# Gate and up products of the last expert layer on 64 array rows each, even experts below and odd experts above

## The chip, the cores and the metric

The kernel runs on one core of a Trainium2 chip. The metric is the device time of one execution in microseconds; three runs of the kernel before gave 1570.0, 1572.08 and 1585.93 us, with a median of 1572.08 us. TensorE is called PE below, its weight loads PEld, VectorE DVE, ScalarE ACT, GpSimd POOL and SyncE SP, as in the profile.

## What is computed

A small language-model tower of four layers over 8 sequences of 256 tokens, each token a row of 64 numbers. Each layer has an attention and a feed-forward part. The change touches the feed-forward part of the last layer, which is a mixture of 8 experts with the 2 best taken:

```python
x = x + y @ wo.T
flat = _rmsnorm(x, ln2_w).reshape(-1, Cx)
probs = jax.nn.softmax(flat @ router_w.T, axis=-1)
tp, ti = jax.lax.top_k(probs, TOPK)
tp = tp / (jnp.sum(tp, axis=-1, keepdims=True) + 1e-09)
weights = jnp.sum(tp[..., None] * jax.nn.one_hot(ti, NE, dtype=flat.dtype), axis=1)
for e in range(NE):
    hh = jax.nn.silu(flat @ w1[e].T) * (flat @ w3[e].T)
    out = out + weights[:, e:e + 1] * (hh @ w2[e].T)
return x + out.reshape(Bx, Tx, Cx)
```

The inner width of an expert is 170, so its gate (`w1`) and up (`w3`) products together have 340 columns, over a contraction of 64.

## The kernel before

The program is written by hand for each engine, with semaphores between them; each engine's order is the order of its code. After a setup (tables, masks, edge counts) every engine runs a loop of four passes. A pass takes two sequences, called chains c = 0 and 1, through all four layers; a chain's 256 tokens are two tiles t of 128. No load from memory happens inside the loop: the weights lie in packs (`pack_late...`) that SP loads at the start.

The stage of the change, at the end of a pass, goes like this:

- DVE squares and sums the rows `x3`, POOL raises the sum to the power -1/2 (L312, `rstd`), and DVE multiplies the rows by it into `xc`, both tiles of a chain in one instruction (L1442).
- `features` on PE (L423, `turn` on L359) turns the two 128x64 tiles of a chain into 64 rows of 256 tokens; `features` on ACT (L770, L775) copies them into rows 0 to 63 of `xT`. Rows 64 to 127 of `xT` were set once: row 64 is one, the others are zero.
- `project` on PE (L431, matmul on L355) forms the 8 router logits from `xT`. `wide(...)` gives a weight with all 128 rows; POOL has zeroed the rows 64 to 127 of these packs (L298) before SP loads them. So the router and the experts run with a contraction of 128, half of it zeros.
- DVE's `route` (L1105), `shift`, and L1448 to L1467 make the two weights per token in `prob`, with one exponential on ACT.
- Meanwhile PE runs the gate and up products (L731 to L737): for x = 0 to 15 (tile x // 8, expert x % 8) and both chains, one matmul of 340 columns into one of three banks in turn. From x = 3 on it waits until DVE is done with the bank's former content (`f4_h`).
- ACT takes tanh of the gate half (L906). DVE makes `(tanh + 1) * gate` for both chains (L1475), then `up * prob * that` for both (L1479), which writes `hid` and raises `f4_h`.
- After the last `f4_h` PE turns `hid` (22 transposes for each tile, L748) and multiplies it with `L3_w2` (44 matmul records for each tile, L758); DVE adds the result to `h`, and the pass ends.

A float32 matmul shows in the trace as two records with a weight load each; a transpose shows as one. The weights `w1` and `w3` are scaled by `ln2_w` once in the setup, by one DVE instruction over 64 rows of 2720 columns (L1017). A place of the program that already has the form that the change uses is the second layer's expert part: `norm_rows` with `xd` as its target (L1082 to L1084) writes each row twice side by side, and `features(..., P)` (L663, L873) turns this into 128 rows, `xT2`, in which rows 64 to 127 repeat rows 0 to 63.

Of the kernel before, what the change touches and what calls it, by code (L numbers as in the profile page):

```python
# [20 lines left out]
P = 128  # L21
D = 64
# [23 lines left out]
def build(nc, dram, out, cols):  # L46
    with ExitStack() as ctx:
# [10 lines left out]
        packs, padded = {}, {}  # L58
        for name, (arr, width) in cols["packs"].items():

            whole = sb("pack_" + name, [P if name in PADDED + ("early64",) else arr, width])
            packs[name] = whole[0:arr, :]
            padded[name] = whole
            if name == "early64":
                h_all = whole[:, 0:2 * SEQS * D].rearrange("p (t d) -> p t d", d=D)
# [45 lines left out]
        ktab = sb("ktab", [8, 8, D])  # L111
        score_tab = sb("score_tab", [P, 8, D])
        vblk = sb("vblk", [P, 4, 2, 9])
        ln1w = w("ln1")
        ln2w = w("ln2")

# [156 lines left out]
        @block.sync  # L273
        def _(sp):
            sp.dma_start(edges_i, dram["edges"]).then_inc(early, 16)
            sp.dma_start(ids_bc_i, dram["ids"].rearrange("(a n) -> a n", a=1).to_broadcast([D, SEQS * T])
                         ).then_inc(early, 16)
            sp.dma_start(ids_tok_i[:], dram["ids_tok"]).then_inc(early, 16)
            sp.dma_start(vecs[:], dram["vecs"].rearrange("(a v) d -> a v d", a=1).to_broadcast([P, 7, D])
                         ).then_inc(early, 16)  # L280
            for name in ("early128", "early64", "early65"):
                sp.dma_start(packs[name], dram[name]).then_inc(early, 16)
            sp.wait_ge(padding, len(PADDED))
            for name in cols["packs"]:
                if not name.startswith("early"):
                    sp.dma_start(packs[name], dram[name]).then_inc(late, 16)
            sp.wait_ge(opened, PASSES)
            sp.dma_start(out.rearrange("(t p) d -> p t d", p=P), h_all).then_inc(stored, 16)
            sp.wait_ge(stored, 16)

        EARLY = 16 * 7
        LATE = 16 * sum(not n.startswith("early") for n in cols["packs"])


        @block.gpsimd
# [57 lines left out]
        def _(pe):  # L353
# [140 lines left out]
            with pe.Fori(0, PASSES) as i:  # L494
# [230 lines left out]
                          lambda s, c, e, kt_: kk[c][:, kt_, 96 + 16 * s:112 + 16 * s], 2, False, causal, 16)  # L725
                features("L3_attn_out", [att[c][:, :, 0:D] for c in CH])
                project(TURN["L3_attn_out"], xT, wide("L3_wo"))
                features("L3_moe_in", xc)
                project(TURN["L3_moe_in"], xT, wide("L3_router"))
                w13 = wide("L3_w13").rearrange("p (e f) -> p e f", e=8)  # L730
                for x in range(16):  # L731
                    t, e = x // 8, x % 8
                    for c in CH:
                        if x >= 3:
                            pe.wait_ge(f4_h, nth(x - 3, c))
                        mm(bank(c, MOE_BANK[x % 3])[:, 0:2 * HIDDEN3], xT[c][:, t * P:(t + 1) * P],
                           w13[:, e, :]).then_inc(f4_gu, 1)  # L737
                for t in TILES:
                    for part in range(3):
                        for c in CH:  # L740
# [23 lines left out]
        def _(act):  # L764
# [43 lines left out]
            with act.Fori(0, PASSES) as i:  # L808
# [87 lines left out]
                    last.then_inc(qk_ready, 1)  # L896
                attention(STEP["L3f"], 2, 2, False, lambda s, c, e, t: 0.25)
                features("L3_attn_out")
                features("L3_moe_in")
                logits_exp(2, 8)  # L900
                for x in range(16):
                    for c in CH:
# [20 lines left out]
        def _(dve):  # L923
# [90 lines left out]
            setup.done(v.tensor_copy(sel_b[:], w("sel8").rearrange("p (a b) -> p a b", a=4)))  # L1014
            setup.done(v.tensor_scalar(w("L3_wqkv"), w("L3_wqkv"), ln1w[:, 0:1], None, ALU.mult))
            setup.done(v.tensor_scalar(w("L3_router"), w("L3_router"), ln2w[:, 0:1], None, ALU.mult))
            setup.done(v.tensor_scalar(w("L3_w13"), w("L3_w13"), ln2w[:, 0:1], None, ALU.mult))  # L1017
            dve.wait_ge(tabmm, 8)
            setup.done(v.tensor_copy(score_tab[0:D].rearrange("p a b -> p (a b)"), ps[0:D, 5, :]))
            setup.after()  # L1020
# [17 lines left out]
            with dve.Fori(0, PASSES) as i:  # L1038
# [400 lines left out]
                inverse_root("L3_rms2", 1e-6)  # L1439
                for c in CH:  # L1440
                    rooted("L3_rms2", c)
                    v.tensor_tensor(xc[c][:], x3[c][:], bcast(rstd[c][:, 0:2], D), ALU.mult).then_inc(rows_ready, 1)  # L1442
                route(8, 8, 2)
                shift(8)

# [158 lines left out]
```

## Time and profile before

| | |
|---|---|
| median of three runs | 1572.08 us |
| span of the profiled execution | 1573.1 us |
| time around that span | the profile shows none |
| mean granted TensorE clock | 0.821 |
| PE busy | 1232.7 us (78%) |
| PEld busy | 959.1 us (61%) |
| DVE busy | 832.4 us (53%) |
| ACT busy | 542.7 us (34%) |
| POOL busy | 161.3 us (10%) |

The profile is of one execution. The busy times are over the whole span and overlap one another; a matmul's record also holds the time that its result takes to come out, so records of one engine can overlap. The granted clock is the share of TensorE's full 2.4 GHz that the chip allowed: 0.5 is 1.2 GHz, 1.0 is 2.4 GHz, and values between are means over a stretch. The chain of waits is the sequence of work that ended last, each piece followed back to what released it.

### The profile page before, as it was taken

How to read it: one execution, taken by the hardware profiler on the slowest of the kernel's cores; microseconds unless marked ns; L12 is line 12 of the kernel's file. 1: busy time of each engine (PE TensorE's matmuls, PEld its weight loads, DVE VectorE, ACT ScalarE, POOL GpSimd, SP SyncE). 2: the span in 40 equal slices, each digit the busy share in tenths (PEclk: the TensorE clock that was granted, in tenths of full speed). 3: DMA queues.
4: the chain of work that ended last, by engine and by line, in shares of the span. 5: the costliest groups of instructions: out<-in, count | busy, mean ns of one | idle time of the engine just before them, and what ended most of it. 6: DMA issues, size and time to landing. Idle time of an engine off the chain costs nothing.

```text
span 1573.1 us, 20111 instructions
## 1 busy us (share of the span) xinstructions
PE 1232.7 (78%) x7273; PEld 959.1 (61%) x7273; DVE 832.4 (53%) x2968; ACT 542.7 (34%) x1427; POOL 161.3 (10%) x159
## 2 busy tenths in 40 slices
PE   2777879885886969877796878987597787988688
PEld 2546759653664848754564757954365675965366
DVE  4865487235446378433364558533463548833435
ACT  0012258211432328420441327721342224822143
POOL 1000050001000041000000023000100005000100
PEclk9877989867796979968787898977787798986769
DMA  7000000000000000000000000000000000000000
GB/s 165 1 1 1 1 1 1 1 1 0 1 2 1 1 0 2 1 1 0 1 1 2 1 1 1 1 1 1 1 1 2 1 1 1 1 1 1 0 1 14
DMA packets 3447, 8.36 MB, mean 5 GB/s; under 512 B 2498, under 2 KB 2819, under 8 KB 3020
## 3 DMA queue, kind: packets, MB, share of 16 engines
q1 hardware_dynamic: 3340, 6.99, 1.9%
q8 instruction: 60, 0.98, 0.3%
q14 instruction: 47, 0.39, 0.1%
HBM read 6.46 MB, written 0.52 MB: 4 GB/s over the span
## 4 chain that ended last, share of the span: by engine, by line
PE 64%; DVE 25%; issue 4%; ACT 3%; POOL 3%; DMA 1%; DVEq 0%; SPq 0%; POOLq 0%
PE ps L355 49%; PE ps L359 15%; POOL rstd L312 3%; DVE sm L1475 2%; ACT pr L800 2%; DVE parts L1048 1%; DVE qT L1479 1%; DVE mx L1155 1%; DVE att L1479 1%; DVE att L1268 1%; DVE qT L963 1%; DMA pack_early<-in_early 1%; DVE xn L1084 1%; DVE qT L961 1%; DVE kk L1287 1%
## 5 line engine op out<-in xcount | busy, mean ns | idle before, releaser
L355 PE MATMUL ps<-pack_late,xT 128*128 128x340 f32 (+6 forms) x608 | 197.8, 489 | 5.3 <-DVE sm L1270 5.1
L312 POOL TENSOR_TENSOR rstd<-st,half 128x2 f32<-128x2 f32 x96 | 68.1, 725 | 1256.8 <-DVE st L1055 1107.4
L355 PEld LDWEIGHTS ps<-pack_late,xT 128*128 128x128 f32 (+1 forms) x608 | 129.5, 261 | 70.8 <-issue 32.9
L800 ACT ACTIVATE pr<-zb,nb,exs 128x128 f32<-128x128 f32 (+1 forms) x256 | 136.9, 536 | 33.1 <-DVE nb L1161 33.1
L775 ACT ACTIVATE xT<-ps 64x256 f32<-64x256 f32 (+1 forms) x80 | 30.3, 378 | 309.8 <-PE ps L359 309.6
L355 PE MATMUL ps<-zT,pack_late 128*64 128x128 f32 x1024 | 125.0, 276 | 0.0
L1243 DVE TENSOR_TENSOR zb<-xn,prob 128x512 f32<-128x512 f32 x128 | 82.0, 687 | 79.9 <-PE ps L359 79.4
L355 PEld LDWEIGHTS ps<-zT,pack_late 128*64 128x64 f32 x1024 | 110.5, 137 | 10.7 <-issue 9.4
L355 PE MATMUL ps<-vv,prT 128*128 128x64 f32 x880 | 113.7, 283 | 0.0
L823 ACT ACTIVATE zT<-ps 128x512 f32<-128x512 f32 x128 | 70.3, 594 | 119.3 <-PE ps L359 119.3
L355 PEld LDWEIGHTS ps<-vv,prT 128*128 128x128 f32 x880 | 110.9, 203 | 0.5
L355 PE MATMUL ps<-kT,qT 128*128 128x128 f32 (+1 forms) x512 | 105.5, 355 | 1.6 <-DVE nb L1161 1.5
L359 PE MATMUL ps<-pack_early,xn 128*64 128x128 f32 x80 | 24.5, 408 | 104.2 <-DVE xn L1084 103.9
L359 PE MATMUL ps<-pack_early,pr 128*128 128x128 f32 x536 | 83.8, 285 | 18.7 <-ACT pr L800 15.9
L359 PE MATMUL ps<-pack_early,att 128*128 128x128 f32 (+3 forms) x456 | 69.6, 305 | 36.6 <-POOL att L325 16.5
L359 PE MATMUL ps<-pack_early,zb 128*128 128x128 f32 x512 | 75.9, 297 | 20.0 <-DVE zb L1243 20.0
L359 PEld LDWEIGHTS ps<-pack_early,att 128*128 128x128 f32 (+3 forms) x456 | 55.1, 152 | 52.3 <-POOL att L325 20.8
L359 PEld LDWEIGHTS ps<-pack_early,pr 128*128 128x128 f32 x536 | 62.9, 146 | 38.1 <-ACT pr L800 25.3
L355 PEld LDWEIGHTS ps<-kT,qT 128*128 128x128 f32 x512 | 79.5, 207 | 9.9 <-DVE nb L1161 3.1
L1151 DVE TENSOR_TENSOR zb<-ps,pack_early 128x256 f32<-128x256 f32 (+1 forms) x128 | 65.3, 552 | 35.3 <-PE ps L355 34.5
L359 PEld LDWEIGHTS ps<-pack_early,zb 128*128 128x128 f32 x512 | 61.0, 151 | 30.4 <-DVE zb L1243 20.8
L359 PEld LDWEIGHTS ps<-pack_early,xn 128*64 128x64 f32 x80 | 7.2, 138 | 118.3 <-DVE xn L1084 118.3
(271 smaller groups left out, 2139.3 us busy)
## 6 DMA issues: line engine op xcount, KB each, us to landing
pack_late<-in_late SPq DMA_DIRECT2D x1, 2752.0 KB
pack_late<-in_late SPq DMA_DIRECT2D x1, 1116.5 KB
pack_early<-in_early SPq DMA_DIRECT2D x1, 704.5 KB
pack_early<-in_early SPq DMA_DIRECT2D x1, 544.0 KB
att<-in_ids SPq DMA_DIRECT2D x1, 512.0 KB
tower_out<-pack_early SPq DMA_DIRECT2D x1, 512.0 KB, 3.9
vecs<-in_vecs SPq DMA_DIRECT2D x1, 224.0 KB
pack_late<-in_late SPq DMA_DIRECT2D x1, 186.9 KB
```

The lines of the kernel that those rows point to most:

```text
L312: nc.gpsimd.tensor_tensor(rstd[c][:, 0:2], st[c][:, 2, 0:2], half[:, 0:1].to_broadcast([P, 2]), ALU.pow).then_inc(rstd_ready, 1)
L355: return nc.tensor.matmul(o, l, r, start=start, stop=stop, **k)
L359: return nc.tensor.transpose(o, i, ident[0:k, 0:k])
L775: a(dst, bank(c, 3)[0:width, 0:T], ACT.Copy).then_inc(feat_ready, 1)
L800: last = a(pr[c][:, x:x + wd], src, ACT.Exp, bias=nb[c][:, 2 * t + e:2 * t + e + 1], scale=scale(s, c, e, t), accum_out=rs[c][:, s % 2, 2 ...
L823: a(zT[x % 2][c][:], bank(c, x % 2), ACT.Copy).then_inc(zT_ready, 1)
L961: v.tensor_scalar(hot_src[:, half_, u, :], iota_b[:], edges[:, 0, bass.ds(i * 16 + (half_ * 8 + u), 1)], None, ALU.is_equal)
L963: last = v.tensor_scalar(hot_dst[:, half_, u, :], iota_b[:], edges[:, 1, bass.ds(i * 16 + (half_ * 8 + u), 1)], None, ALU.is_equal)
L1151: last[c] = done(v.tensor_tensor(room[t], scored[t], bcast_heads(masks[t], heads), ALU.add))
L1243: v.tensor_tensor(zb[x % 2][c][:], bcast_heads(xn[c][:, t, :], 8), bcast(prob[c][:, t, 8 * k8:8 * k8 + 8], D), ALU.mult).then_inc(z_ready, 1)
L1475: last[c] = done(v.scalar_tensor_tensor(th[c][:, x % 3, :], th[c][:, x % 3, :], 1.0, bank(c, MOE_BANK[x % 3])[:, 0:HIDDEN3], ALU.add, ALU. ...
L1479: v.scalar_tensor_tensor(hid[t][c][:, e * HIDDEN3:(e + 1) * HIDDEN3], bank(c, MOE_BANK[x % 3])[:, HIDDEN3:2 * HIDDEN3], prob[c][:, t, e:e ...
```

## The change

The weights `w1` and `w3` leave the pack and get a tile of their own, `w13`, of 128 rows: rows 0 to 63 hold the experts 0, 2, 4, 6 and rows 64 to 127 the experts 1, 3, 5, 7. They are loaded by two DMAs of 64 rows each, and the two scale vectors are loaded twice into `ln_twice`. DVE writes each row twice side by side into `xd`, so that the transposes give `xT2` with the 64 features in both halves. An expert's matmul then takes the 64 rows of its own half from both operands; the router takes the lower 64 rows. The order of the matmuls and the waits stay as they were.

```diff
+            if name == "late64":
+                width = cols["pieces"]["L3_w13"][1]
             whole = sb("pack_" + name, [P if name in PADDED + ("early64",) else arr, width])
...
+        w13 = sb("w13", [P, 4, 2 * HIDDEN3])
+        ln_twice = sb("ln_twice", [P, 2])
...
-                if not name.startswith("early"):
+                if name == "late64":
+                    at, to = cols["pieces"]["L3_w13"][1:3]
+                    sp.dma_start(packs[name], dram[name][:, 0:at]).then_inc(late, 16)
+                    experts = dram[name][:, at:at + to].rearrange("p (j a f) -> p j a f", j=4, a=2)
+                    at = cols["pieces"]["ln1"][1]
+                    for half_ in range(2):
+                        r = slice(D * half_, D * half_ + D)
+                        sp.dma_start(w13[r, :, :], experts[:, :, half_, :]).then_inc(late, 16)
+                        sp.dma_start(ln_twice[r, :], dram[name][:, at:at + 2]).then_inc(late, 16)
+                elif not name.startswith("early"):
...
-                features("L3_moe_in", xc)
-                project(TURN["L3_moe_in"], xT, wide("L3_router"))
-                w13 = wide("L3_w13").rearrange("p (e f) -> p e f", e=8)
+                features("L3_moe_in", [xd[c][:].rearrange("p t a d -> p t (a d)") for c in CH], P)
+                project(TURN["L3_moe_in"], xT2, w("L3_router"))
...
-                        mm(bank(c, MOE_BANK[x % 3])[:, 0:2 * HIDDEN3], xT[c][:, t * P:(t + 1) * P],
-                           w13[:, e, :]).then_inc(f4_gu, 1)
+                        r = slice(D * (e % 2), D * (e % 2) + D)
+                        mm(bank(c, MOE_BANK[x % 3])[:, 0:2 * HIDDEN3], xT2[c][r, t * P:(t + 1) * P],
+                           w13[r, e // 2, :]).then_inc(f4_gu, 1)
...
-                features("L3_moe_in")
+                features("L3_moe_in", P)
...
-            setup.done(v.tensor_scalar(w("L3_w13"), w("L3_w13"), ln2w[:, 0:1], None, ALU.mult))
+            setup.done(v.tensor_scalar(w13[:], w13[:], ln_twice[:, 1:2], None, ALU.mult))
...
-                    v.tensor_tensor(xc[c][:], x3[c][:], bcast(rstd[c][:, 0:2], D), ALU.mult).then_inc(rows_ready, 1)
+                    for t in TILES:
+                        q = v.tensor_scalar(xd[c][:, t], bcast_heads(x3[c][:, t, :], 2), rstd[c][:, t:t + 1], None, ALU.mult)
+                    q.then_inc(rows_ready, 1)
```

On PE, before, from the transposes of the normalized rows (`xc0`, `xc1`: chains 0 and 1) to the first gate and up products, whose moving weights lie in the pack `pack_late64` and whose stationary features are `xT0` and `xT1`:

```order
L359 MATMUL ps<-pack_early128,xc0 64x128 x2
L359 MATMUL ps<-pack_early128,xc1 64x128 x2
L355 MATMUL ps<-pack_late64,xT0 128x8 x2
L355 MATMUL ps<-pack_late64,xT1 128x8 x2
L355 MATMUL ps<-pack_late64,xT0 128x340
L355 MATMUL ps<-pack_late64,xT1 128x340
```

The same place on PE in the change, where `xd` holds the doubled rows, `xT20` and `xT21` are the 128-row features of chains 0 and 1, and `w13` the experts in two halves:

```order
L372 MATMUL ps<-pack_early128,xd0 128x128 x2
L372 MATMUL ps<-pack_early128,xd1 128x128 x2
L368 MATMUL ps<-pack_late64,xT20 128x8 x2
L368 MATMUL ps<-pack_late64,xT21 128x8 x2
L368 MATMUL ps<-w13,xT20 128x340
L368 MATMUL ps<-w13,xT21 128x340
```

No matmul changes its place: the last two rows come 16 times, the first pair on the lower rows (expert 0), the second on the upper (expert 1), and so on, chain 0 ahead of chain 1 each time. The transposes give 128 rows in place of 64.

On DVE, before, from the variance of the normalization to the router's logits (`lg0`, `lg1`):

```order
L1070 TENSOR_SCALAR st0<-st0 128x2
L1070 TENSOR_SCALAR st1<-st1 128x2
L1442 TENSOR_TENSOR xc0<-x30,rstd0 128x128
L1442 TENSOR_TENSOR xc1<-x31,rstd1 128x128
L1111 COPY lg0<-ps 128x2x8
```

The same place on DVE in the change:

```order
L1083 TENSOR_SCALAR st0<-st0 128x2
L1083 TENSOR_SCALAR st1<-st1 128x2
L1456 TENSOR_SCALAR xd0<-x30,rstd0 128x128 x2
L1456 TENSOR_SCALAR xd1<-x31,rstd1 128x128 x2
L1124 COPY lg0<-ps 128x2x8
```

A chain's two tiles take two instructions of 128 columns each, where one instruction of 128 columns took both.

## Rows read from the trace of the kernel before

**Rows 1.** The page: the span, and the granted clock in 40 slices.

```profile
span 1573.1 us, 20111 instructions
...
PEclk9877989867796979968787898977787798986769
```

**Rows 2.** The chain of waits, last pass: start us, us, what.

```profile
1529.21 7.77 PE ps L355 x20
...
1538.29 0.54 DVE sm L1475 x2
1538.83 0.61 DVE att L1479 x2
...
1552.57 0.32 DVE qT L1479
```

**Rows 3.** Windows: stretch, engines' busy us (records), granted clock PEclk, DMA share, GB/s.

```profile
1531.10:1535.90 4.80, 4.80 (x9) 2.82 (x9) 4.45 (x40) 1.39 (x6) 0.00 (x0) 0.50 0.01 2
1535.90:1552.90 17.00, 15.96 (x56) 10.22 (x54) 16.73 (x59) 8.84 (x29) 0.00 (x0) 1.00 0.00 0
1552.90:1567.80 14.90, 14.75 (x132) 14.61 (x132) 1.05 (x5) 5.83 (x16) 0.00 (x0) 1.00 0.00 1
...
1163.80:1180.80 17.00, 16.98 (x60) 10.90 (x58) 16.91 (x65) 9.07 (x29) 0.00 (x0) 1.00 0.00 0
```

**Rows 4.** Timeline of ACT, tanh, third and last pass: start, us, [idle before <-releaser].

```profile
1163.29 0.31 ACT L906 ACTIVATE sm<-ps 128x170 f32<-128x170 f32 x1 [0.41 <-PE ps L355]
...
1533.39 0.31 ACT L906 ACTIVATE sm<-ps 128x170 f32<-128x170 f32 x1 [0.41 <-PE ps L355]
1534.53 0.31 ACT L906 ACTIVATE sm<-ps 128x170 f32<-128x170 f32 x1 [0.82 <-PE ps L355]
```

**Rows 5.** Timeline of the weight loads of the gate and up products, last pass.

```profile
1531.45 0.34 PEld L355 LDWEIGHTS ps<-pack_late,xT 128*128 128x128 f32 x1 [0.23 <-issue]
1532.02 0.34 PEld L355 LDWEIGHTS ps<-pack_late,xT 128*128 128x128 f32 x1 [0.23 <-issue]
```

**Rows 6.** Timeline, last pass, from the root to the features of the experts.

```profile
1526.84 1.36 POOL L312 TENSOR_TENSOR rstd<-st,half 128x2 f32<-128x2 f32 x2 [30.72 <-DVE st L1070]
...
1528.58 0.18 PEld L359 LDWEIGHTS ps<-pack_early,xc 128*64 128x64 f32 x2 [0.48 <-DVE xc L1442]
...
1529.25 0.38 ACT L775 ACTIVATE xT<-ps 64x256 f32<-64x256 f32 x1 [0.29 <-PE ps L359]
```

**Rows 7.** Timeline, last pass, the same steps in the second layer, which doubles rows.

```profile
1436.01 1.37 POOL L312 TENSOR_TENSOR rstd<-st,half 128x2 f32<-128x2 f32 x2 [21.03 <-DVE st L1055]
...
1438.07 0.29 PEld L359 LDWEIGHTS ps<-pack_early,xd 128*128 128x128 f32 x2 [0.38 <-DVE xd L1084]
...
1438.80 0.38 ACT L775 ACTIVATE xT<-ps 128x256 f32<-128x256 f32 x1 [0.29 <-PE ps L359]
```

**Rows 8.** Windows, last pass, of stretches with few and with many 64-row matmuls.

```profile
1419.84:1423.26 3.42, 2.66 (x22) 2.21 (x22) 2.12 (x12) 1.00 (x2) 0.00 (x0) 1.00 0.00 0
1423.26:1430.08 6.82, 6.30 (x19) 3.35 (x19) 1.58 (x6) 1.95 (x8) 0.00 (x0) 0.50 0.00 0
...
1303.80:1310.60 6.80, 3.96 (x17) 1.94 (x16) 6.80 (x12) 2.77 (x6) 2.41 (x2) 1.00 0.00 0
```

**Rows 9.** Timeline of PE in the stretches of rows 8; 64*128 is rows by columns.

```profile
1304.93 1.98 PE L355 MATMUL ps<-pack_late,xT 128*128 128x512 f32 x4 [1.06 <-DVE sm L1270]
...
1419.77 2.07 PE L355 MATMUL ps<-pack_late,pT 64*128 64x64 f32 x16
...
1425.16 1.22 PE L355 MATMUL ps<-pT 64*128 64x256 f32 x2
```

**Rows 10.** Timeline of DVE, end of the setup: scaling of weights.

```profile
92.56 0.27 DVE L1015 TENSOR_SCALAR pack_late<-pack_late 64x128 f32<-64x128 f32 x1
...
92.89 1.62 DVE L1017 TENSOR_SCALAR pack_late<-pack_late 64x2720 f32<-64x2720 f32 x1
```

More of the change, by code:

```diff
@@ L291, in build @@
         EARLY = 16 * 7
-        LATE = 16 * sum(not n.startswith("early") for n in cols["packs"])
+        LATE = 16 * (4 + sum(not n.startswith("early") for n in cols["packs"]))
         @block.gpsimd
```

## The prediction

> **What bounds the kernel now.** The page comes first: a span of 1573.1 us and a granted clock that moves between its two levels all through the span [rows 1]. So each stage has to be read at the level that it runs at, and the stage of the change most of all. The chain of waits of the last pass comes next [rows 2]: from 1529.21 us, 7.77 us of the chain lie on PE (router, then gate and up products); after that it lies on DVE, in pairs of 0.54 and 0.61 us, 1.15 us for one expert of both chains, until the last `f4_h` at 1552.57 + 0.32 = 1552.89 us. The windows show why it changes sides [rows 3]: until 1535.90 the clock is 0.50 (1.2 GHz), from there on 1.00 (2.4 GHz). At the low level PE is the slow one: tanh follows each matmul, and its starts are 1.14 us apart (1533.39, 1534.53) [rows 4], while the weight loads, two to a matmul, come every 0.57 us [rows 5]. One expert of both chains is four such slots, 2.27 us, twice the 1.15 us of DVE. At the high level a slot is half, the four take 1.13 us, and PE and DVE run level. So this stage stays at DVE's pace only because the clock rises early in it. The first product began two matmuls ahead of 1533.39, at 1533.39 - 2 x 1.133 = 1531.1 us, and the clock rose 4.8 us later; in the third pass the same reckoning gives 1163.29 - 2.27 = 1161.0 us and a clock of 1.00 from 1163.80 [rows 3, 4], 2.8 us later. In both passes PE had done nothing but full-height (128-row) matmuls in between.
>
> **What half-height matmuls do to the clock.** This decides the case, and the trace has such matmuls in the second layer [rows 8, 9]. From 1419.84 to 1423.26 us PE was busy for 2.66 of 3.42 us, 16 of its 22 records with 64 rows, at 1.00; then the clock fell. From 1423.26 to 1430.08 it was busy for 6.30 of 6.82 us, most of it with 64-row matmuls, and the clock stayed at 0.50 to the end. Against that, from 1303.80 to 1310.60, with full-height matmuls, PE was busy for 3.96 of 6.80 us and the clock stayed at 1.00; and in rows 3 it rose behind 4.80 us of full-height ones. So a nearly closed row of 64-row matmuls did not raise the clock here, where a row of full-height ones did.
>
> The Trainium skill (TensorE: Matmul & The Clock Gate, What's actually happening) puts the clock down to how busy TensorE has been recently; read as time busy, it would raise the clock here as before, which is the first rival below. The rows just named speak against that reading.
>
> **The change part by part, in one pass.**
> Features: DVE now takes two instructions for a chain in place of one, and the transposes load 128 columns in place of 64. The second layer has this form already. There the second chain's root ends at 1436.01 + 1.37 = 1437.38 us, its transposes start at 1438.07 and its copy on ACT at 1438.80, 1.42 us after the root [rows 7]; here it is 1526.84 + 1.36 = 1528.20 to 1529.25, 1.05 us [rows 6]. Both are at 0.50, and both lie on the chain. Added: 0.37 us, so the first product starts at 1531.1 + 0.4 = 1531.5 us. ACT's copy stays at 0.38 us, and the router keeps its number of matmuls.
>
> Gate and up products: 32 matmuls of 340 columns remain, 64 slots of 0.57 us at the low clock. What is new is that two neighbours can use different rows. The trace of before has no two matmuls on disjoint rows, so I bound this from both sides. One end is no overlap, four slots for one expert of both chains, 2.27 us. The other is a perfect one, two slots, 1.13 us. The nearest rows show a weight load of 0.34 us inside a slot of 0.57 us in which a matmul streams [rows 5]: the array does take two things at once. But the order puts chain 0 ahead of chain 1 on the same rows, and only then comes the other half. If starts stay in program order, only the last slot of one expert and the first of the next can run together: of four slots one is hidden, three are left, 1.70 us. I take three. In two of these three slots half of the array still stands idle, so I expect the clock to stay at 0.50 as in rows 8, through the whole stage. DVE then no longer sets the pace (1.15 us), and the last product ends at 1531.5 + 16 x 1.70 + 0.57 = 1559.3 us. Behind it come tanh 0.31, DVE 0.33 and 0.61 and the hand-overs, 1.3 us: `f4_h` is complete at 1560.6 us, 7.7 us later than now.
>
> Behind the stage: 22 transposes and 44 matmul records for each tile, 14.9 us, run at 1.00 today [rows 3]. They are full-height, so the clock should rise under them, but, as above, only 2.8 to 4.8 us after they begin, and what runs until then takes twice its time: a loss of 1.4 to 2.4 us; I take 2.0. The next pass begins behind a drain and DVE work in any case.
>
> The sum of a pass is +7.7 + 2.0 = +9.7 us, with 0.4 of features in it; four passes, +38.8 us.
>
> Setup: DVE's scaling runs over 1360 columns in place of 2720. The row of 128 columns takes 0.27 us, the one of 2720 takes 1.62 us [rows 10], which is 0.52 ns for a column; 1360 columns come to 0.91 us. It lies on the chain: -0.7 us, once. POOL's smaller memset lets SP issue the late loads sooner, and four more DMAs follow; DVE comes to its wait for these loads at the end of the setup, right ahead of 92.56 us, so I cost them at nothing. Without that cover it would be an issue time each, some 2 us once.
>
> The total is +38.8 - 0.7 = +38 us. The span is 1573.1 us, 1.0 us above the median of the runs, and the profile shows no time around it; the difference is added to the median: 1572.1 + 38 = 1610 us.
>
> **The rivals.**
> *The clock rises as before* (not slower). This needs a clock that follows time busy, or matmuls that overlap so well that both halves are full. Then DVE sets the pace as now. Four passes cost 4 x 0.37 = +1.5 us for features, the setup gives back 0.7, and tanh may come up to 0.4 us sooner in each pass while the clock is still low. That makes 1571 to 1573 us. For it speaks that both halves of the array are used in turn; against it rows 8, and the order of the chains, which allows one overlap in four slots. It decides as soon as one expert of both chains takes under DVE's 1.15 us.
>
> The Trainium skill (TensorEngine Tiling (Array Packing), Key Properties) says that different tiles run weight loads and matmuls in parallel. By that, three slots is the least that this order allows, and four is too many; no run so far shows it.
>
> *No overlap at all.* If matmuls on disjoint rows run one after the other, the slots stay at four, with half of the array idle in every one, and the clock surely stays low: 32 x 1.133 = 36.3 us, so `f4_h` is complete at 1531.5 + 36.3 + 1.3 = 1569.1 us, +16.2 us, with the stage behind it +18.2 us. Four passes and the setup: +72 us, 1644 us. For it speaks that no row of before shows two matmuls at once; against it only that the weight loads do run beside them.
>
> *In between:* the clock rises in some passes or late in the stage, some 1580 to 1600 us.
>
> **How the numbers follow.** Three slots at the low clock: 0.60, 1610 us, its own range 1598 (nothing lost behind the stage, 4 x 7.7 - 0.7 = +30, and a little less delay) to 1620 (2.4 us behind it and overlaps that miss by a tenth of a slot). No overlap: 0.22, 1644 us, up to 1650. As before: 0.14. In between: 0.04. Both slow cases together hold 0.82, so the range is 1592 to 1650 us. A measurement of this kernel can tell about 1% from no change, 16 us here. Faster by over 1% would need more than the first rival can give: 0.03. Within 1% is most of the first rival: 0.12. Slower by over 1% is the rest: 0.85.
>
> **What would show it.** Right: the granted clock stays at 0.50 from the first gate and up product to the transposes of `hid`, in every pass; the 340-column matmuls come in a rhythm of 1.70 us for one expert of both chains, with two of them starting together once in four; the chain of waits lies on PE through the stage; the last `f4_h` comes some 7.7 us later in a pass; the transposes behind it start at the low clock. Wrong in its main step: a clock of 1.00 in the stage and pairs of 1.15 us on DVE. Wrong in the overlap alone: the clock at 0.50 and a rhythm of 2.27 us. The features' 0.4 us and the setup's 0.7 us can be read by themselves from the same rows as here.

## The result and the profile after

The changed kernel took 1602.5 us (median of four runs, 1591.05 to 1612.56) beside 1577.4 us for the kernel before on the same chip: a ratio of 1.0152, 95% interval 1.010 to 1.0204. It is slower, and the time lies in the range that was forecast, but the rise of 25 us is two thirds of the 38 us forecast, and it does not have the reason forecast. Ratios and their intervals are of the fast runs alone, here and below, so a ratio need not be the quotient of the medians beside it. The profiled execution of the change took 1612.56 us around a span of 1610.5 us, the longest of the four; its span is 37.4 us above that of before. The page answers to [rows 1]:

```profile
span 1610.5 us, 20123 instructions
...
PE 1269.1 (79%) x7273; PEld 992.8 (62%) x7273; DVE 831.1 (52%) x2976; ACT 542.6 (34%) x1427; POOL 158.9 (10%) x159
...
PEclk9977999765685989857676799976567797995868
```

PE has as many records as before and is busy 36 us longer, all other engines do what they did: PE ran more of its work at the low clock (mean 0.79, before 0.821). The chain of waits of the last pass, as [rows 2]:

```profile
1563.01 0.71 POOL rstd L325
...
1565.63 8.95 PE ps L368 x26
...
1575.24 0.61 DVE att L1494 x2
1575.85 0.48 DVE sm L1490 x2
...
1588.28 0.31 DVE qT L1494
1588.60 0.04 issue
1588.64 4.29 PE ps L372 x22
1592.93 4.86 PE ps L368 x44
```

The stage did not become PE's. As before it goes over to DVE, in pairs of 0.48 + 0.61 = 1.09 us (before 1.15 us). From the root to the last `f4_h` it takes 1588.59 - 1563.01 = 25.6 us; before it was 1552.89 - 1526.84 = 26.05 us. So the changed stage got half a microsecond shorter (in the third pass half a microsecond longer, as the kernel before had an early rise of the clock there). What got longer lies behind it, in the transposes of `hid`. The same piece of before's chain:

```profile
1552.93 2.62 PE ps L359 x22
1555.56 4.86 PE ps L355 x44
```

4.29 us in place of 2.62 us. The windows say why, as [rows 3]:

```profile
1567.29:1575.49 8.20, 8.20 (x24) 5.21 (x25) 7.38 (x51) 2.70 (x11) 0.00 (x0) 0.50 0.00 1
1575.49:1588.60 13.11, 11.30 (x44) 6.79 (x41) 13.11 (x50) 7.01 (x23) 0.00 (x0) 1.00 0.00 0
1588.60:1605.07 16.47, 16.42 (x132) 16.26 (x132) 0.98 (x4) 6.29 (x16) 0.00 (x0) 0.90 0.00 1
```

The clock rose 8.2 us after the first product's first record. In the kernel before that record starts at 1530.74 us, a little ahead of the 1531.1 us reckoned in the prediction, so the rise there came 5.2 us after it. In the change the clock stayed up to the stage's end and fell once behind it, under the transposes. In the 8.2 us at 0.50 PE began 24 of the 64 records; one after the other, at 0.57 us a slot, it could be 14. So two products run at once. The first rows of PE, and of ACT as in [rows 4], show how:

```profile
1567.29 1.50 PE L368 MATMUL ps<-w,xT 64*128 64x340 f32 x4
```

```profile
1569.24 0.29 ACT L919 ACTIVATE sm<-ps 128x170 f32<-128x170 f32 x1
1569.94 0.72 ACT L919 ACTIVATE sm<-ps 128x170 f32<-128x170 f32 x3 [0.40 <-PE ps L368]
```

Four records, two whole products, lie within 1.50 us; one after the other, the fourth alone would start 3 x 0.57 = 1.70 us behind the first. The records do not name the rows. But in program order the second product uses the same rows as the first with other weights, and the next one on the other rows is the third. ACT's tanh bear out that it is the third that ran beside the first, ahead of the second: one tanh, then a wait, then three at once. Had the second run beside the first, two would have been ready together. So ACT learned of the products in program order, though they did not start in it. Of the first products only those of x = 2 ran alone, because x = 3 had to wait for its bank.

The features and the setup, as [rows 6, 10]:

```profile
1563.01 1.36 POOL L325 TENSOR_TENSOR rstd<-st,half 128x2 f32<-128x2 f32 x2 [30.73 <-DVE st L1083]
...
1565.67 0.38 ACT L788 ACTIVATE xT<-ps 128x256 f32<-128x256 f32 x1 [0.28 <-PE ps L372]
```

```profile
89.34 0.91 DVE L1030 TENSOR_SCALAR w<-w,ln_twice 128x1360 f32<-128x1360 f32 x1
```

From the end of the second root to the second copy it is now 1565.67 - 1564.37 = 1.30 us (before 1.05 us): +0.25 us. The scaling takes 0.91 us in place of 1.62 us.

All of this is +1.2 us in the last pass, from the copy of the last attention's features to the last copy of the pass (41.54 us, before 40.34 us). The first two passes add as much and the third 2.2 us, so it is about 6 us in four passes. The span grew by 37.4 us. Cut at the starts of ACT's feature copies (L775, in the change L788), the two spans stand like this (us, four passes added up; the last row ends in the last pass with that pass's last copy; differences are of the unrounded sums):

| part of the pass | before | after | difference |
|---|---|---|---|
| up to the first of these copies | 119.8 | 116.8 | -3.0 |
| first attention's output to the second layer's expert features | 681.2 | 682.3 | +1.1 |
| from there to the last attention's output ("the stretch") | 508.0 | 533.6 | +25.6 |
| from there to the features of the changed stage | 21.7 | 22.6 | +1.0 |
| from there to the first copy of the next pass | 232.8 | 245.5 | +12.7 |

The -3.0 us of the setup hold the scaling's 0.7 us; the rest varies by itself (three kernels below with the old setup, `delay`, `delay_double` and `delay_mid`, were 1.4 to 5.4 us early at the same place). Two thirds of the loss lie in the stretch, which has no edit in it. Its windows, pass by pass, of the kernel before and then of the change (columns as in [rows 3]):

```profile
289.89:417.24 127.35, 97.47 (x438) 66.16 (x438) 48.87 (x223) 32.09 (x96) 8.68 (x12) 0.71 0.00 1
658.53:785.88 127.35, 97.45 (x438) 66.14 (x438) 48.88 (x223) 32.09 (x96) 8.68 (x12) 0.71 0.00 1
1027.05:1153.06 126.01, 95.12 (x438) 64.62 (x438) 48.88 (x223) 32.02 (x96) 8.68 (x12) 0.74 0.00 1
1395.90:1523.17 127.27, 97.39 (x438) 66.12 (x438) 48.87 (x223) 32.09 (x97) 8.67 (x12) 0.71 0.00 1
```

```profile
287.48:422.90 135.42, 106.22 (x438) 73.78 (x438) 48.78 (x222) 32.14 (x97) 8.67 (x12) 0.65 0.00 1
669.78:805.22 135.44, 106.23 (x438) 73.81 (x438) 48.77 (x222) 32.14 (x96) 8.67 (x12) 0.65 0.00 1
1052.12:1187.55 135.43, 106.21 (x438) 73.84 (x438) 48.78 (x222) 32.13 (x96) 8.67 (x12) 0.65 0.00 1
1432.01:1559.34 127.33, 97.43 (x438) 66.17 (x438) 48.90 (x223) 32.09 (x96) 8.67 (x12) 0.71 0.00 1
```

Read the record counts first: 438 records of PE and 48.8 to 48.9 us of DVE in all eight. Only the clock differs, 0.65 against 0.71 to 0.74, and with it 8 to 9 us. The fourth pass of the change runs this stretch as the kernel before does, to 0.1 us, though the same products preceded it. And the first pass is 8.1 us longer although its stretch lies ahead of the first product of the changed stage: these 8.1 of the 25.6 us cannot come from the changed stage.

The 2.2 us ahead of the stretch show what goes with its length. First the kernel before, first pass; then the change, first and fourth pass:

```profile
287.69:289.89 2.20, 0.41 (x2) 0.14 (x2) 1.40 (x10) 0.00 (x1) 1.36 (x2) 1.00 0.02 4
```

```profile
285.28:287.48 2.20, 0.64 (x3) 0.20 (x3) 1.33 (x7) 0.00 (x1) 1.36 (x2) 0.50 0.02 4
1429.80:1432.01 2.21, 0.41 (x2) 0.14 (x2) 1.40 (x11) 0.00 (x0) 1.36 (x2) 1.00 0.02 4
```

Where the clock is still up when the stretch begins, it is short; where the clock has fallen some 2.2 us ahead of it, it is long. The start of the next pass tells the same (first pass, from the end of `L3_w2` to the first feature copy, before and after):

```profile
461.76:488.09 26.33, 17.00 (x83) 11.25 (x82) 11.20 (x23) 4.17 (x5) 0.00 (x0) 0.74 0.01 2
```

```profile
468.62:499.18 30.56, 20.64 (x83) 14.49 (x82) 11.37 (x25) 4.17 (x5) 0.00 (x0) 0.63 0.01 2
```

The theory taken to the chip: the change costs a pass about 1.2 us by itself; the rest comes from untouched stages that meet another clock because a pass reaches them at another moment. The rival: the half-height products themselves, by what they do to the clock, are felt in the stages behind.

### The profile page after: what moved, and what is told of

The parts are those of the page before. It is cut to its first block, busy times and chain, and to the rows that moved or that the text cites. A ratio compares the mean times of both kernels' runs of the same rounds, so it can differ in the third digit from the quotient of the medians.

```text
span 1610.5 us, 20123 instructions
## 1 busy us (share of the span) xinstructions
PE 1269.1 (79%) x7273; PEld 992.8 (62%) x7273; DVE 831.1 (52%) x2976; ACT 542.6 (34%) x1427; POOL 158.9 (10%) x159
## 4 chain that ended last, share of the span: by engine, by line
PE 67%; DVE 23%; issue 4%; POOL 3%; ACT 2%; DMA 1%; DVEq 0%; SPq 0%; POOLq 0%
PE ps L368 51%; PE ps L372 16%; POOL rstd L325 2%; ACT pr L813 2%; DVE sm L1490 2%; DVE parts L1061 1%; DVE qT L1494 1%; DVE mx L1168 1%; DVE att L1281 1%; DVE qT L976 1%; DVE xn L1097 1%; DVE att L1494 1%; DVE qT L974 1%; DMA pack_early<-in_early 1%; DVE kk L1300 1%
## 5 line engine op out<-in xcount | busy, mean ns | idle before, releaser
L788 ACT ACTIVATE xT<-ps 64x256 f32<-64x256 f32 (+1 forms) x80 | 30.3, 379 | 333.5 <-PE ps L372 333.3
L368 PE MATMUL ps<-zT,pack_late 128*64 128x128 f32 x1024 | 127.2, 279 | 0.0
L368 PE MATMUL ps<-pack_late,xT 128*128 128x64 f32 (+4 forms) x352 | 119.5, 502 | 4.7 <-DVE sm L1283 4.5
L368 PEld LDWEIGHTS ps<-vv,prT 128*128 128x128 f32 x880 | 114.4, 208 | 0.3
L372 PE MATMUL ps<-pack_early,att 128*128 128x128 f32 (+3 forms) x456 | 76.0, 326 | 40.0 <-POOL att L338 16.5
L368 PEld LDWEIGHTS ps<-pack_late,xT 128*128 128x128 f32 (+1 forms) x352 | 78.6, 304 | 45.5 <-issue 28.2
L368 PE MATMUL ps<-kT,qT 128*128 128x128 f32 (+1 forms) x512 | 101.4, 344 | 3.9 <-DVE nb L1174 3.7
L372 PE MATMUL ps<-pack_early,pr 128*128 128x128 f32 x536 | 87.7, 296 | 16.8 <-ACT pr L813 14.2
L372 PEld LDWEIGHTS ps<-pack_early,att 128*128 128x128 f32 (+3 forms) x456 | 61.3, 164 | 56.6 <-POOL att L338 20.7
L372 PEld LDWEIGHTS ps<-pack_early,pr 128*128 128x128 f32 x536 | 66.6, 153 | 37.0 <-ACT pr L813 25.1
L368 PEld LDWEIGHTS ps<-kT,qT 128*128 128x128 f32 x512 | 76.1, 199 | 11.3 <-DVE nb L1174 5.3
```

What stands on the lines that cost most here:

```text
L368: return nc.tensor.matmul(o, l, r, start=start, stop=stop, **k)
L372: return nc.tensor.transpose(o, i, ident[0:k, 0:k])
L788: a(dst, bank(c, 3)[0:width, 0:T], ACT.Copy).then_inc(feat_ready, 1)
```

## The experiments

Ratios are to the kernel before, run on the same chip beside each.

**Full-height products (`full_rows`).**

```diff
-                        r = slice(D * (e % 2), D * (e % 2) + D)
+                        r = slice(0, P)
```

> The changed kernel with everything kept (doubled rows, four more loads, shorter scaling) but the products over all 128 rows: each product then sums an even and an odd expert. Theory: the half height alone delays the rise of the clock in the stage (8.2 us after the first product, before the change 4.8 us), and a fall behind it costs the 22 transposes 1.7 us; the rest of the loss is a clock that falls otherwise in stages that were not touched, because a pass comes later against it. With full height the clock should rise about 5 us after the first product, the DVE pairs be 1.15 us, the transposes take 2.6 us again, and the time be that of the kernel before plus 4 x 0.38 - 0.7 = +1 us: 1572 to 1584 us beside 1577, passes of 368 to 371 us. Rival: the 0.38 us of the doubled features is enough by itself to shift the clock in the other stages: the stage reads as before, but the time is 1590 us or more and passes last near 382 us.

Measured: 1574.35 us beside 1571.41 us, 1.0002 (0.9974 to 1.0031). In the profile the clock rose 4.7 to 6.1 us after the first product and the DVE pairs were back. So doubled rows, more loads and the shorter scaling cost nothing that can be measured, and without the half height the loss is not there. But in this profiled execution, the longest of twelve (1588 us), the stretch took 133.8 us in two passes, the first and the third, without one half-height product in the expert stage. The first two passes:

```profile
288.53:422.35 133.82, 104.00 (x438) 70.74 (x438) 48.85 (x222) 32.09 (x96) 8.66 (x12) 0.67 0.00 1
664.92:792.30 127.38, 97.47 (x438) 66.16 (x438) 48.94 (x223) 32.04 (x96) 8.67 (x12) 0.72 0.00 1
```

**One half only (`lower_rows`).**

```diff
-                        r = slice(D * (e % 2), D * (e % 2) + D)
+                        r = slice(0, D)
```

> The changed kernel with every product on the lower 64 rows, so that no two can lie on different rows; odd experts then use the weights of the even ones. Theory: the halves run side by side in the change, and this is what lets the clock rise at all; without it one expert of both chains takes four slots of 0.57 us, 2.27 us, the clock stays at 0.50 through the stage, the last f4_h comes about 15 us later in a pass than in the change, and the time is 1640 to 1665 us. Rival: the clock rises with 64 rows too, only later; then DVE sets the pace from there, and the time lies within 15 us of the changed kernel's 1602 us.

Measured: 1649.3 us beside 1571.4 us, 1.0482 (1.0437 to 1.0527). The stage's window in the last pass of the profiled execution, the longest of six:

```profile
1608.77:1644.60 35.83, 35.83 (x64) 21.12 (x65) 22.09 (x95) 9.90 (x33) 0.00 (x0) 0.50 0.00 0
```

64 records in 35.83 us, 0.56 us each, the clock at 0.50 throughout; the other three passes read the same. This is the forecast's rival without overlap (1644 us; 36.3 us for these products). Half-height products that run alone never raised the clock here; in pairs they did.

**A delay in the kernel before (`delay`).** DVE gets six idle additions in front of the last pair of `f4_h`; PE's instructions are untouched.

```diff
+                    if x == 15:
+                        for spare in sq + fill + pen:
+                            v.tensor_tensor(spare[:], x3[0][:], x3[1][:], ALU.add)
```

> The kernel before, with six additions of 128x128 on DVE (about 0.2 us each, 1.2 us together) ahead of the last pair of f4_h in every pass; PE's instructions are those of before. Theory: the changed stage costs a pass only about 1.2 us by itself, and the rest of the loss comes from the clock falling otherwise in untouched stages once a pass ends later. Then this delay alone lengthens passes by more than itself: passes well over 370 us, and a time of 1588 to 1605 us. Rival: the rest of the loss needs the half-height products (their lower activity is still felt later), and a delay costs what it lasts: 4 x 1.2 = 4.8 us, 1578 to 1586 us, with the clock in the stages behind as before.

Measured: 1596.3 us beside 1571.4 us, 1.0119 (1.007 to 1.0168), while the delay itself is some 4.8 us or 0.3%. The stretch in its four passes:

```profile
289.05:424.53 135.48, 106.25 (x438) 73.82 (x438) 48.83 (x222) 32.10 (x97) 8.66 (x12) 0.65 0.00 1
668.12:801.92 133.80, 103.94 (x438) 70.73 (x438) 48.84 (x222) 32.09 (x96) 8.67 (x12) 0.67 0.00 1
1044.62:1171.83 127.21, 97.30 (x438) 66.08 (x438) 48.94 (x223) 32.04 (x96) 8.66 (x12) 0.71 0.00 1
1418.88:1554.37 135.49, 106.24 (x438) 73.83 (x438) 48.83 (x222) 32.09 (x96) 8.67 (x12) 0.65 0.00 1
```

The 135.4 us of the change appear to 0.1 us in a kernel with full-height products, so the rival falls as the only cause. But the first of these rows lies ahead of the kernel's first delay, as that of the change lies ahead of its first half-height product. Only the second and fourth can be put down to the delay, and one profile cannot show that they are more than what executions differ by; that the delay costs more than it lasts is shown by the ratio.

**Twice the delay (`delay_double`).** The same with twelve additions.

> The kernel before with twelve additions on DVE ahead of the last pair of f4_h in every pass, twice the delay of the run delay (2.4 us in place of 1.2 us). Theory: what a delay costs beyond itself is which clock the later stages meet, and that does not grow with the delay: the sum is 4 x 2.4 = 9.6 us plus a part that may be smaller or larger than the 15 to 20 us seen behind 1.2 us, so 1581 to 1605 us, not twice the loss. Rival: the cost grows with the delay (each microsecond of DVE costs about four): 1571 + 2 x 24 = 1619 us.

Measured: 1588.9 us beside 1571.1 us, 1.0092 (1.0058 to 1.0125): not more than behind half the delay. In its profile the stretch took 135.5 us in the first pass, ahead of any delay, and 127.2 to 127.4 us in the three behind one. The cost lies at another place. In all four passes the clock fell under the transposes of `hid`, as in the change, though every product is full-height. In the last pass:

```profile
1574.32 4.03 PE ps L359 x22
```

From there to the end of `L3_w2` it is 16.4 us (14.75 us before), the same 1.7 us that the change loses there. Four times (2.4 + 1.7) us is 16 us, beside the 14 us of the ratio. So a longer wait of PE at the stage's end brings this fall too; it does not need the half height.

**A delay in mid-pass (`delay_mid`).** The six additions stand ahead of the second layer's expert normalization instead.

```diff
+                for spare in x3 + fill + pen:
+                    v.tensor_tensor(spare[:], xT[0][:].rearrange("p (t d) -> p t d", t=4)[:, 0:2], xT[1][:].rearrange("p (t d) -> p t d", t=4)[:, 0:2], ALU.add)
                 norm_rows("L1_ffn_pre", h)
```

> The kernel before, with six additions of 128x128 on DVE (1.2 us) in the middle of each pass, right ahead of the normalization for the second layer's expert part; the end of the pass, the pass's start and all of PE are as before. Behind this place lies the stretch from the copy of the second layer's expert features to the copy of the last attention's output features, which lasted 126 to 127.4 us in the kernel before and 133.8 to 135.5 us in three passes of the change, with no edit in it. Theory: which of these it is depends on when the pass comes to it, nothing else; moved by 1.2 us it takes one of the long forms in some passes of four at least, while the stretches ahead of it keep 63.2 and 98.0 us, and the time rises by more than 4 x 1.2 = 4.8 us: 1580 to 1610 us. Rival: the long forms need something that the end of a pass leaves behind; then all four passes keep 126 to 127.4 us and the time rises by 4.8 us or less.

Measured: 1583.75 us beside 1576.77 us, 1.0024 (0.9983 to 1.0065), which cannot be told from the delay alone. The stretch changed in all four passes, but into neither the short form of the kernel before nor the long ones of the change; the last two passes read like the second row:

```profile
286.22:418.41 132.19, 103.08 (x438) 71.06 (x438) 48.79 (x222) 32.15 (x96) 8.67 (x12) 0.68 0.00 1
661.46:791.09 129.63, 100.45 (x438) 70.39 (x438) 48.84 (x222) 32.09 (x96) 8.66 (x12) 0.68 0.00 1
```

So moving the arrival does change the stretch with the pass's end untouched, which the rival did not allow. The additions also make PE wait longer right ahead of the stretch, and this run cannot tell the two apart. My expectation of the long forms, and of a rise beyond the delay, was not met.

**Fillers in the changed stage (`tail_fill`).**

```diff
+                    if x >= 9:
+                        for c in CH:
+                            mm(bank(c, 2)[:, 256:384], ident, ident)
```

> The changed kernel, with two more full-height matmuls of 128 columns on PE behind the products of each of the last seven experts (x = 9 to 15), into columns of a bank that nothing reads. They lie where PE waits for DVE. Theory: the clock falls behind the stage because half-height products with pauses count for too little; with the fillers it stays at 1.00, the 22 transposes take 2.6 us in place of 4.29 us, and the part of the pass up to there is 1.7 us shorter than in the change: 4 x 1.7 = 7 us less at least, 1585 to 1596 us beside 1602. Rival: the fall at the stage's end does not come from the height of the products; then it stays and the time stays within 4 us, or grows where the fillers hold up the products.

Measured: 1589.5 us beside 1571.4 us, 1.0102 (1.0052 to 1.0152). The last pass in the chain of waits:

```profile
1549.10 0.71 POOL rstd L325
...
1551.71 26.53 PE ps L368 x96
...
1579.31 2.63 PE ps L372 x22
```

The transposes are back at 2.63 us: the clock stayed up. But the fillers held up the products, and root to transposes is 30.2 us (25.6 us in the change). The time fell within my bounds for another reason than mine: in its profile only one pass of four had the long stretch (135.5 us), and that is the first, ahead of the first filler. The intervals of this run and of the change overlap.

**Chains on the halves (`chain_halves`).** All eight experts lie in both halves; chain 0 takes the lower, chain 1 the upper rows.

```diff
-        w13 = sb("w13", [P, 4, 2 * HIDDEN3])
+        w13 = sb("w13", [P, 8, 2 * HIDDEN3])
...
-                        sp.dma_start(w13[r, :, :], experts[:, :, half_, :]).then_inc(late, 16)
+                        sp.dma_start(w13[r, :, :], experts).then_inc(late, 16)
...
-                        r = slice(D * (e % 2), D * (e % 2) + D)
+                        r = slice(D * c, D * c + D)
...
-                           w13[r, e // 2, :]).then_inc(f4_gu, 1)
+                           w13[r, e, :]).then_inc(f4_gu, 1)
```

> The changed kernel with the halves given to the chains in place of the experts: all eight experts lie in both halves of the weights, chain 0 uses the lower and chain 1 the upper rows, so the two products of every expert can run side by side and none waits alone for a neighbour. Theory: in the change the clock rises 8.2 us after the first product (before the change 4.8 us) because an expert runs alone with half of the rows still (x = 2 while x = 3 waits for its bank). With all pairs closed it should rise after 5 to 6 us, and the first products come in pairs every 0.57 us. The total still depends on how later stages meet the clock: in each pass the unchanged stretch from the second layer's expert features to the last attention lasts either 126 to 127 us or 134 to 135.5 us, as in all runs so far: 1570 to 1605 us. Rival: any half-height product delays the rise, paired or not: 8 us as in the change.

Measured: 1580.6 us beside 1573.3 us, 1.0028 (0.9994 to 1.0062). My reason for the late rise fell: with all products in pairs the clock still rose only 8.6 us after the first one.

```profile
1530.83:1539.42 8.59, 7.72 (x27) 5.72 (x28) 7.70 (x52) 2.99 (x12) 0.00 (x0) 0.50 0.00 1
```

Yet it loses much less than the change, and the intervals do not overlap. In its profile all four stretches took 127.2 to 127.4 us, and the clock fell under the transposes as in the change. So half-height products with the same late rise and early fall cost next to nothing where the stretch keeps its clock.

**Filled waits at the pass's start (`warm_before`, `warm_after`).**

```diff
+                pe.wait_ge(a0_max, 1)
+                for k in range(12):
+                    mm(bank(0, 0)[:, 0:P], ident, ident)
...
+                for k in range(20):
+                    mm(bank(0, 0)[:, 0:P], ident, ident)
                 features("L0_ffn_in", xn)
                 project(TURN["L0_ffn_in"], xT, wide("L0_gate"))
+                for k in range(16):
+                    mm(bank(0, 0)[:, 0:P], ident, ident)
```

> The kernel before, with full-height float32 matmuls of 128x128 into a bank that nothing reads, in three waits of PE at the start of each pass: 12 where PE waits for the first attention's probabilities (4.1 us), 20 where it waits for the normalized rows of the first expert part (5.8 us) and 16 where it waits for that part's products (5.0 us). At 1.00 one takes about 0.21 us. Theory: what these stages cost is decided by the clock that they meet, and that by what PE did just before. With the waits filled the clock stays at 1.00 from 477.8 to 508.5 us; PE's work on the chain there (10.3 us, 2.9 us and 3.8 us at 0.50) is nearly halved: about 6 to 8 us less in a pass, 25 to 32 us in all, 1540 to 1550 us beside 1571. Rival: the fall is not from PE's waits (the kinds of matmuls there, or a rhythm of the chip's own): the clock falls all the same, the fillers then run at half speed, overrun their waits and cost time: 1575 us or more.

> The changed kernel with the fillers behind its last seven experts (as in the run tail_fill) and the same three filled waits at the start of a pass as in warm_before. Theory: most of the change's loss sits in these unchanged stages; with the clock held up there the loss beside warm_before shrinks to what the changed stage costs by itself (about 0.4 us of features in a pass, and what a later rise of the clock costs or the overlap gives): within 8 us of warm_before, both under 1560 us. Rival: the half-height products cost the pass time wherever the clock stands later: 15 us or more above warm_before.

Measured: 1585.7 us, 1.0087 (1.0061 to 1.0114), and 1605.0 us, 1.0215 (1.0182 to 1.0249), beside 1571.1 us. Both totals missed. Where the fillers lie they did what they should: from the copy of the first expert part's features to that of the second layer's attention it was 60.8 to 61.1 us (before 63.2 us), against about 1 us more in the step ahead. But behind them it took about 1 us more up to the stretch, and the stretch, which had no fillers, rose to 131.9 to 132.5 us in both. What was won early was lost later, in stages without an edit. `warm_after` also bears the hold-up of `tail_fill`.

**Filled waits through the whole pass (`warm_all_before`, `warm_all_after`).** A helper `warm(count, spare)` with the same matmul, also ahead of six feature steps (20, 9, 9, 11, 30, 20) and of one router step (6) in the layers behind; none lies in the changed stage.

> The kernel before with full-height fillers (128x128 float32) in PE's longer waits through the whole pass, not only at its start as in warm_before: 12, 20 and 16 at the first layer, 20 at the second layer's attention, 9 at its expert part, 9, 11, 6, 30 and 20 ahead of the stages of the third and fourth layer, each about 70% of the wait that it lies in. Theory: warm_before held the clock up where it filled (2.4 us less in the first attention and expert part of each pass) and lost more in the unfilled stretch of the layers behind (135 us in place of 127 us, 18 to 25 us of it more at 0.50). Filled as well, this stretch should fall below 120 us and the whole to 1480 to 1550 us. Rival: the stretch's clock does not follow what PE does ahead of it; then it stays at 127 to 135 us, the fillers overrun, and the time is 1590 us or more.

> The changed kernel with the same fillers through the whole pass as in warm_all_before (none in the changed stage). Theory: with the clock held up elsewhere what is left is what the change itself costs: about 1 us in a pass (features 0.25 us, transposes behind the stage at 0.50 for 1.7 us, the stage 0.85 us shorter), so 2 to 8 us above warm_all_before, both well under 1571 us. Rival: the half-height products leave the later stages at a lower clock wherever these start; then the distance is 15 us or more, as between the two kernels without fillers (25 us).

Measured: 1525.0 us and 1524.8 us beside 1573.3 us: 0.9685 (0.9633 to 0.9737) and 0.9661 (0.9613 to 0.9709). Both beat both kernels. The page's clock row and two stretches of `warm_all_before`, then of `warm_all_after`:

```profile
PEclk9889989998798989988788999999679998998989
...
283.17:400.22 117.05, 104.65 (x590) 80.77 (x590) 48.93 (x223) 31.82 (x96) 8.68 (x12) 0.88 0.00 1
639.99:762.21 122.22, 110.59 (x590) 84.31 (x590) 48.97 (x223) 31.98 (x97) 8.68 (x12) 0.83 0.00 1
```

```profile
PEclk9999989999798989987787998989777998998878
...
279.11:391.88 112.77, 98.38 (x590) 75.24 (x590) 48.92 (x223) 31.92 (x97) 8.68 (x12) 0.94 0.00 1
630.89:751.40 120.51, 108.98 (x590) 83.67 (x590) 48.96 (x223) 31.98 (x97) 8.67 (x12) 0.84 0.00 1
```

PE does 152 records more in the stretch, at a clock of 0.83 to 0.94 in place of 0.65 to 0.74, and the stretch is 4 to 15 us shorter than in the kernel before. With the clock higher, before and change stand level: of the 25 us between them nothing can be seen, though the intervals would still hide the change's own 6 us. The expectation that the change would lie 2 to 8 us above was not met by the medians, and within their intervals it is not refuted. In `warm_all_before` two of the four stretches stayed above the 120 us expected (122.2 us).

The Trainium skill (TensorE: Matmul & The Clock Gate, HAM oscillation) says that long waits of PE between bursts throttle it, so that each next burst starts at the low clock. These two runs, with full-height work in the waits, agree: mean clock 0.904 and 0.900 in place of 0.821, and 48 us less.

## Why the prediction was right and wrong

The direction, the range and the size of the small terms came out; the steps that made up most of the total did not. What the prediction named as the sign of being wrong in its main step is what the profile shows: a clock of 1.00 in the stage and DVE's pairs (1.09 us).

- Features: +0.37 us forecast, +0.25 us measured at the copy. Setup: -0.7 us forecast, 1.62 to 0.91 us measured. Right in kind and size.
- Overlap: "three are left, 1.70 us" failed. I let starts stay in program order, so that one slot in four would be hidden; the chip ran the third product beside the first, and two slots are left where both halves have work. It is close to the end that I called perfect: 24 records began in 8.2 us.
- Clock in the stage: "I expect the clock to stay at 0.50 ... through the whole stage" failed. It rose in all four passes, 7.9 to 8.2 us after the first product. That half-height matmuls raise it later than full-height ones held (8.6 us where all are paired, never where they run alone in `lower_rows`, and 2.8 to 6.1 us at full height). So the stage stayed DVE's and the last `f4_h` came 0.5 us earlier from the root in the last pass, not 7.7 us later. The largest term of the sum, +31 us, was not there.
- Behind the stage: +2.0 us (1.4 to 2.4) forecast, +1.67 us measured. The place and size were right, the reason not: the clock was up at the end of the stage and fell after it.
- The pass's end: "The next pass begins behind a drain and DVE work in any case" costed everything beyond it at nothing. This step hid the real loss. In the profiled execution 27 us in the stretch and in the part ahead of it, and some 8 us at the starts of passes, come from untouched stages; 8 of the 27 us fall in the first pass, ahead of the changed stage.

The forecast was +38 us; the medians rose by 25 us, and only the profiled execution, the longest, by 37 us. That rise has other terms than the forecast: about 6 us from the change itself, and the rest from the clock of stages that it does not touch. That the time lies in the range is chance. The first rival ("the clock rises as before") had the stage right, and would have missed the total for the same reason as the forecast.

What is shown: the untouched stages run the same records at a lower clock, and that is where the profiled loss lies. Long stretches come without any half-height product (`full_rows`, `delay`), and half-height products in another order lose next to nothing. The length of the stretch goes with the clock at its start. In all eleven profiles without fillers in the stretch, 44 passes, it took 126.0 to 127.4 us where the clock fell at its first copy or up to 0.3 us behind it, and 129.6 to 135.5 us where the clock had fallen 1.1 to 2.4 us ahead of it, with half-height products and without.

What stays open is what puts this fall on one side of the stretch's start or the other, and what each part holds of the 25 us between the medians: the split is of one execution. In five profiles (the change, `full_rows`, `delay`, `delay_double`, `tail_fill`) the stretch was long in the first pass already, ahead of every edit in the loop, and single executions of one kernel differ by 1% (1568 to 1583 us for the kernel before in one series).

## What to carry to other kernels

Where PE's clock rises and falls several times in a pass, a local edit has two prices: its own, read from its stage, and that of all later stages that meet the clock at another moment. Compare the same untouched stage pass by pass, by records, clock and length, and ask whether the edit had run by then, before the edit is blamed or praised. Where PE is on the chain behind its own waits, full-height matmuls put into all of these waits were worth 3% here; put into some of them, at the pass's start alone, they cost 1%.

## What the hardware showed unexpectedly

Products on disjoint row halves started out of program order here, and were signalled in it: two products lay within 1.50 us, and the third's end was passed on only with the second's, at 1569.9 us, three tanh at once. That it was the third is read from the tanh, as said above. The Trainium skill (TensorE: Matmul & The Clock Gate, The mechanism) says that matmuls keep program order at start and at end; the trace agrees for what other engines are told, and by the reading above not for the starts, where the measurement decides. The Trainium skill (TensorEngine Tiling (Array Packing), Key Properties) has tiles work independently, and the 24 records in 8.2 us agree.

Unchanged code with the same 438 records of PE took 126.0 to 135.5 us, in few distinct lengths that came back to 0.1 us in different kernels.
